# T sums spread over the first turns, a third pair of banks and a second buffer of plain weights

### Which function is being tuned?

```python
row_idx, col_idx = np.triu_indices(NUM_FIELDS, k=1)   # 16 fields, 120 pairs
p = emb_inputs[:, row_idx]                            # 2048 x 120 x 256
q = emb_inputs[:, col_idx]
out = jnp.einsum('bpe,pef->bpf', p, weight) * q + bias
```

### Which lines change?

Stages go from 28 to 26, which pays for a second buffer of plain weights. Units alternate between the two buffers, so rounding weights waits for four halves back instead of two. In turns without a Strassen unit, the first half moves from one pair of banks of `parts` to the other from turn to turn; with `sums` this makes three pairs. The fourth quarter of the first source (tile 1, chunk 1) is issued by ScalarE between the weights of the first and the second pair. The T sums of row 0, all four ahead of the first turn before, are put between other operations of VectorE. The LO part of the next row's second tile goes ahead of VectorE's `multiply_c11`.

```diff
-STAGES = 28
+STAGES = 26
...
+    resting = 0                                   # all_turns
...
-                banks = SUMS if with_a or m == 1 else len(strassens) % 2
+                banks = SUMS if with_a or m == 1 else (len(strassens) + resting) % 2
...
+            resting = 0 if with_a else resting + 1
...
-        w_plain = sbuf("w_plain", [P, 2, CHUNKS, 2, P], F32R)
+        w_plain = sbuf("w_plain", [P, 2, 2, CHUNKS, 2, P], F32R)
...
-            load_row_0(1, 1)                      # SyncE
...
-                    if half.banks != SUMS and half.strassens >= 2:
-                        pe.wait_ge(s_multiplied, 4 * (half.strassens - 1))
+                    if half.banks != SUMS:
+                        user = half.strassens - 1 - (half.strassens - 1 - half.banks) % 2
+                        if user >= 0:
+                            pe.wait_ge(s_multiplied, 4 * (user + 1))
...
-                if half.count >= 2:               # round_weights, ScalarE
-                    act.wait_ge(plain_done, half.count - 1)
-                nc.scalar.copy(w_plain[:, HI, half.m], raw_of(half.unit)[:, half.m::2]).then_inc(w_hi_ready, 1)
+                if half.count >= 4:
+                    act.wait_ge(plain_done, half.count - 3)
+                nc.scalar.copy(w_plain[:, half.unit.n % 2, HI, half.m], raw_of(half.unit)[:, half.m::2]).then_inc(w_hi_ready, 1)
...
-            for n in range(2):                    # ScalarE, head
-                act.dma_start(raw[:, n], wt[:, n]).then_inc(raw_landed[n], 16)
+            act.dma_start(raw[:, 0], wt[:, 0]).then_inc(raw_landed[0], 16)
+            act.dma_start(first(0)[:, 1, tile(1)], x_cols[:, PASS_OF[0], SOURCE_OF[0], 1, tile(1)]
+                          ).then_inc(first_landed[1][1], 16)
+            act.dma_start(raw[:, 1], wt[:, 1]).then_inc(raw_landed[1], 16)
...
             def prepare_row_late(turn):           # VectorE
-                if lowers_next(turn, 1) and lowers_both(turn) and has_t(turn.row):
-                    low_row(turn.row + 1, 1)
                 if sums_t2_t4(turn) and sums_t1_t3(turn):
                     sum_t2_t4(turn.row + 1)
...
-            for t in range(TILES):
-                for c in range(CHUNKS):
-                    low_row_0(t, c)
-            sum_t1_t3(0)
-            sum_t2_t4(0)
+            low_row_0(0, 0)
+            low_row_0(0, 1)
+            low_row_0(1, 0)
+            sum_t(0, T1, first(0)[:, 0, tile(1)], first(0)[:, 0, tile(0)])
+            low_row_0(1, 1)
             for turn in TURNS:
...
                         multiply(turn.halves[0])
+                    if turn is TURNS[1]:
+                        sum_t(0, T3, first(0)[:, 1, tile(1)], first(0)[:, 0, tile(1)])
...
                     multiply(turn.halves[-1])
+                if turn is TURNS[0]:
+                    dve.wait_ge(t_summed[T1], 1)
+                    sum_t(0, T2, first(0)[:, 1, tile(1)], t_raw[:, T1])
+                if turn is TURNS[1]:
+                    dve.wait_ge(t_summed[T2], 1)
+                    sum_t(0, T4, first(0)[:, 1, tile(0)], t_raw[:, T2])
+                if lowers_next(turn, 1) and lowers_both(turn) and has_t(turn.row):
+                    low_row(turn.row + 1, 1)
                 if a:
                     multiply_c11(a, turn.h_c1)
```

More of the change, by code:

```diff
@@ L502, in first_unit @@
                         pe.wait_ge(part, 1)
-                    pe.matmul(banks[0][0], w_plain[:, w, 0, PLAIN_BLOCK[0][c]], x_split[:, 0, x, c, tile(0)],
+                    pe.matmul(banks[0][0], w_plain[:, 0, w, 0, PLAIN_BLOCK[0][c]], x_split[:, 0, x, c, tile(0)],
                               start=k == 0, stop=k == len(order) - 1)
@@ L510, in first_unit @@
                         for w, x in PRODUCTS:
-                            mm = pe.matmul(banks[half.m][t], w_plain[:, w, half.m, PLAIN_BLOCK[half.m][c]],
+                            mm = pe.matmul(banks[half.m][t], w_plain[:, half.unit.n % 2, w, half.m, PLAIN_BLOCK[half.m][c]],
                                            x_split[:, 0, x, c, tile(t)],
@@ L532, in plain @@
                     for w, x in PRODUCTS:
-                        mm = pe.matmul(bank, w_plain[:, w, m, PLAIN_BLOCK[m][c]],
+                        mm = pe.matmul(bank, w_plain[:, u.n % 2, w, m, PLAIN_BLOCK[m][c]],
                                        x_split[:, turn.row % 2, x, c, tile(t)],
@@ L553, in last_plain @@
                         for w, x in PRODUCTS:
-                            mm = pe.matmul(last_bank(k), w_plain[:, w, half.m, PLAIN_BLOCK[half.m][c]],
+                            mm = pe.matmul(last_bank(k), w_plain[:, half.unit.n % 2, w, half.m, PLAIN_BLOCK[half.m][c]],
                                            x_split[:, turn.row % 2, x, c, piece],
@@ L878, in low_weights @@
                 pool.wait_ge(w_hi_ready, half.count + 1)
-                nc.gpsimd.tensor_tensor(w_plain[:, LO, half.m], raw_of(half.unit)[:, half.m::2],
-                                        w_plain[:, HI, half.m].bitcast(F32), ALU.subtract).then_inc(w_lo_ready, 1)
+                nc.gpsimd.tensor_tensor(w_plain[:, half.unit.n % 2, LO, half.m], raw_of(half.unit)[:, half.m::2],
+                                        w_plain[:, half.unit.n % 2, HI, half.m].bitcast(F32), ALU.subtract).then_inc(w_lo_ready, 1)
             def sum_s1_s3_s2(s):
```

### What does the profiler show before the change?

How to read it: one execution, slowest core, us unless ns; L and a number is a source line. 1 busy time by engine, 2 the same in 40 slices (tenths; PEclk the granted TensorE clock), 3 DMA queues, 4 the chain that set the end, 5 groups by cost and what they waited for, 6 DMA issues and landing times.

```text
span 182.3 us, 3253 instructions; the slowest of 8 cores (178.8 to 182.3 us)
## 1 busy us (share of the span) xinstructions
PE 165.6 (91%) x698; PEld 131.6 (72%) x698; DVE 135.5 (74%) x166; ACT 133.6 (73%) x224; POOL 96.8 (53%) x155
## 2 busy tenths in 40 slices
PE   5675899999999979999999999989979999999970
PEld 4353686887688847888888888868858688888860
DVE  1138455998949995999979976886799596887960
ACT  3321568987779669978889989665966979987590
POOL 0221473671223896996968774511199498654100
PEclk9999789999999999999999999999999999999998
DMA  4999999999999999999999999999999943554777
GB/s 83 284 244 360 333 337 351 373 276 356 404 311 289 298 335 320 299 388 252 345 315 340 314 320 321 393 374 343 303 219 393 361 199 131 232 232 180 283 298 165
DMA packets 14563, 54.49 MB, mean 299 GB/s; under 512 B 1744, under 2 KB 2000, under 8 KB 12496
## 3 DMA queue, kind: packets, MB, share of 16 engines
q1 hardware_dynamic: 11232, 38.82, 62.8%
q10 hardware_dynamic: 3312, 15.47, 27.0%
HBM read 22.82 MB, written 31.46 MB: 298 GB/s over the span
## 4 chain that ended last, share of the span: by engine, by line
PE 72%; DVE 8%; issue 6%; DMA 6%; ACT 3%; POOL 1%; SPq 1%; DVEq 0%; ACTq 0%; POOLq 0%
PE parts L562 33%; PE sums L533 26%; PE parts L533 10%; DMA fields<-xt 6%; DVE staged L1014 3%; DVE x_split L964 2%; PE parts L554 1%; DVE t_raw L977 1%; POOL w_plain L879 1%; DVE staged L1018 1%; PE sums L511 1%; ACT staged L872 1%; PE sums L554 1%; SPq L452 1%; DVE t_split L970 1%
## 5 line engine op out<-in xcount | busy, mean ns | idle before, releaser
L533 PE MATMUL sums<-x_split,w_plain 128*128 128x512 f32 x264 | 66.2, 392 | 0.7 <-DVE staged L1014 0.5
L533 PEld LDWEIGHTS sums<-x_split,w_plain 128*128 128x128 f32 x264 | 49.7, 189 | 12.3 <-issue 1.8
L879 POOL TENSOR_TENSOR w_plain<-raw,w_plain 128x256 fp32r<-128x256 f32 x34 | 26.6, 781 | 52.3 <-ACT w_plain L684 52.2
L755 ACT ACTIVATE staged<-staged,biases 128x1024 f32<-128x1024 f32 x32 | 37.0, 1155 | 16.7 <-DVE staged L1014 16.7
L562 PE MATMUL parts<-t_split,w_strassen 128*128 128x512 f32 x156 | 42.4, 391 | 0.3 <-DVE t_split L970 0.2
L1014 DVE TENSOR_TENSOR staged<-sums,fields 128x1024 f32<-128x1024 f32 x23 | 28.1, 1221 | 11.3 <-PE sums L533 11.1
L1018 DVE TENSOR_TENSOR staged<-parts,fields 128x512 f32<-128x512 f32 x52 | 34.6, 685 | 1.5 <-PE parts L562 0.2
L562 PEld LDWEIGHTS parts<-t_split,w_strassen 128*128 128x128 f32 x156 | 29.0, 188 | 7.7 <-issue 1.9
L562 PE MATMUL parts<-x_split,w_strassen 128*128 128x512 f32 x117 | 31.3, 390 | 0.5 <-DVE staged L1014 0.5
L533 PE MATMUL parts<-x_split,w_plain 128*128 128x512 f32 x96 | 25.1, 410 | 3.7 <-DVE staged L1014 1.8
L562 PEld LDWEIGHTS parts<-x_split,w_strassen 128*128 128x128 f32 x117 | 21.9, 188 | 5.4 <-issue 0.8
(11 more groups left out here) (42 smaller groups left out, 168.1 us busy)
## 6 DMA issues: line engine op xcount, KB each, us to landing
out<-staged SPq DMA_DIRECT2D x58, 512.0 KB, 13.1
fields<-xt ACTq DMA_DIRECT2D x12, 1024.0 KB, 13.7
fields<-xt SPq DMA_DIRECT2D x4, 1024.0 KB, 17.3
raw<-wt ACTq DMA_DIRECT2D x11, 256.0 KB, 9.0
fields<-xt SPq DMA_DIRECT2D x4, 256.0 KB, 7.0
fields<-xt SPq DMA_DIRECT2D x2, 512.0 KB, 12.3
raw<-wt SPq DMA_DIRECT2D x4, 256.0 KB, 14.6
out<-staged SPq DMA_DIRECT2D x3, 256.0 KB, 4.3
```

The lines of the kernel that those rows point to most:

```text
L533: mm = pe.matmul(bank, w_plain[:, w, m, PLAIN_BLOCK[m][c]], x_split[:, turn.row % 2, x, c, tile(t)], start=(c == 0 and w == HI and x == HI ...
L755: nc.scalar.activation(two_stages(half.h), two_stages(half.h), ACTF.Identity, bias=bias(half.unit, half.m)).then_inc(biased, 1)
L879: nc.gpsimd.tensor_tensor(w_plain[:, LO, half.m], raw_of(half.unit)[:, half.m::2], w_plain[:, HI, half.m].bitcast(F32), ALU.subtract).then ...
```

### What were the times without the change?

| what | value |
|---|---|
| time, median of 3 runs | 185.69 us (185.09 to 186.19) |
| the profiled execution's own time | 183.85 us |
| span of its slowest core, core 1 | 182.3 us (all cores 178.8 to 182.3) |
| TensorE busy | 165.6 us, 91% of the span, 698 matmuls |
| VectorE, ScalarE, GpSimd busy | 74%, 73%, 53% |
| mean granted TensorE clock of the cores | 0.984 to 0.998 |
| DMA | 54.49 MB, mean 299 GB/s |

### Faster or slower?

Run time went up by 1.5%.

The changed kernel takes 188.41 us (187.95 to 188.90, 4 runs) against 185.69 us before (185.09 to 186.19): the ratio is 1.015 with a 95% interval of 1.0104 to 1.0195. It is slower. The profiled execution took 188.28 us, and its cores' spans are 182.7 to 186.7 us where they were 178.8 to 182.3.

The account below looks back on a forecast made before the run. The prediction took TensorE to bound the kernel nearly everywhere. Head costs of 2.1 + 1.8 + 1.7 = 5.6 us, less 1.2 us for the DMA, left about 4.4 us gained: 181.3 us, range 179.3 to 184.3.

Parts of the forecast that it names:

- the strongest way to be slower: Full DMA queues deliver second fields no earlier; sooner stores and two stages fewer make VectorE wait: near 186.8 us, slower 0.05.
- The gain of the head: At the kernel's start, TensorE's two waits and the lowered clock cost 5.6 us; less 1.2 us, about 4.4 us remain.
- two waits of TensorE: In the head: 2.14 us for the first source's fourth quarter, 1.82 us for banks held until VectorE multiplies after T sums.
- The clock that was to be won back: After the head's pauses the granted clock is 0.79 over 8 us, against 1.00 later: about 1.7 us of lost work.
- The 1.2 us taken off for the DMA: Deduction from the head's gain: first second field lands near 16 us, multiplies can't start much earlier, next fields queue behind.
- The tenths from the extra bank pairs: Later in the kernel, extra bank pairs may give some tenths of the 1.5 idle us in the 120 to 136 stretch.

### Why was the prediction wrong?

The main cause of the measured outcome, 1.5% slower, is the ring of stages cut from 28 to 26. With that one edit alone the kernel before became 2.16% slower (1.0156 to 1.0276), about 4 us. With 28 stages put back, and one buffer of plain weights to make room, the changed kernel was at most slightly faster than before, by 0.5% (ratio 0.9909 to 0.9996). The two ratios, 1.0216 and 0.9953, multiply to 1.017, and 1.015 was measured for the whole change. The prediction forecast 181.3 us, faster, and failed at two steps.

**The two stages fewer.** The sum of the prediction has no term for them. They stand only in its sentence on the strongest way to be slower, with 186.8 us, and slower got a chance of 0.05; 188.41 us was measured. A reason to price them was in its own rows: the DMA share is 1.01 and 1.04 in the stretches that it cites. The changed kernel's page shows a DMA share of 90% or more from about 5 to 145 us. A store then lands late, 25.2 us after its issue in the changed kernel's chain of waits, and the number of stages sets how far VectorE, and TensorE behind it, may run ahead of the stores. The two stages are one pair of 14, but the stores aren't issued in the order of the ring, so the wait moved from a store issued at 88.09 us to one issued at 93.31 us. VectorE's waits on stores rose from 1.2 to 7.1 us per core. On the slowest core TensorE stood still for 3.47 us, and its next 12 matmuls took 4.40 in place of 2.99 us. A full DMA is needed as well: with 26 stages and 2.75 MB less stored in the head, the four cores that ran at a granted clock of 0.98 and more had no wait on stores.

**The gain of the head, 2.1 + 1.8 + 1.7 us less 1.2 for the DMA.** The prediction took two waits of TensorE from one core as costs of the kernel. On that core, core 1, the slowest before, both waits went, and the load that ScalarE issues in turn 13, a fixed place in its list at about 100 us, came at 99.31 instead of 103.64 us: 4.3 us earlier where 4.4 had been forecast. But the two waits stood at full size there alone; of the other seven cores, one had waits of 1.0 and 1.8 us, one of 0.7 us, and the rest none that reached 0.5 us. On six of the eight VectorE waited instead for a second field near 31 us, 1.1 to 4.6 us, which an earlier start of TensorE did not shorten: the mean wait there is 2.1 us before and after, and the mean time of that load is 102.0 us before and 101.9 us after. The time is that of the slowest core, so a gain on one core is worth only its distance to the next, here 182.3 against 182.1 us.

And what core 1 had gained was taken back. VectorE's waits on stores were none on this core before. After, there are 7.3 us, of which 5.86 us are one wait that ends at 115.06 us:

```profile
DVE staged L1019 <- DMA out<-staged: 7.3, 2, 5.9
```

The load of turn 16, about 30 us further in the same list, came at 130.84 us on this core, 1.2 us later than before. The same shows with 28 stages when a 1 MB load is issued a turn later and so out of the head's way: the waits for fields fell from 1.7 to 0.1 us per core, those on stores rose from 2.4 to 3.7 us, and the time hardly moved (0.9967 of before, beside 0.9953 without this edit). In these runs an earlier head mostly came to the stage wait earlier.

How much more the DMA could give is open. It moves 330 GB/s in the 50 us from 70 to 120 us of the changed kernel's slowest core, at a share of 1.00; but at the same share it moves 400 GB/s from 113 to 120 us, so the share does not show the ceiling. The Trainium skill, HBM Reference, section Specifications (TRN2), puts a core's part at about 358 GB/s when both cores of a pair stream; the trace agrees on the mean, with 330 GB/s just below it, and goes above it for these 7 us.

**The smaller steps.** The clock that was to be won back, 1.7 us, is no gain that can be counted on. On core 1 the second turn's 24 matmuls took 7.55 us before and 5.88 us after, so they won the 1.7 us. But the first turn's matmuls on that core lost more: the rows from about 9 us on add up to 6.3 us before and 8.9 us after, with a granted clock of 1.00 and 0.62 from 9 to 17 us. The mean granted clock of its first 27 us fell from 0.94 to 0.87, though its pauses are gone; over the 8 cores it went from 0.955 to 0.938. That the 4.3 us of core 1 come so near to the forecast is therefore in part luck, as the sum did not have this loss. The 1.2 us taken off for the DMA were not measured as a term of their own. The tenths from the extra bank pairs didn't show: from the load of turn 13 to that of turn 16 the changed kernel with 28 stages takes 26.7 us and the kernel before 26.6, though waits on stores that are 1.2 us longer in the whole run may hide them. What the second buffer of plain weights does by itself was not isolated and stays open.

### What carries over to other kernels?

Where the DMA share is 1.0 for most of the span, the buffers between the last engine and the stores are no spare room. Before giving some up, find in the program which store each slot will wait for, and when that store is issued, since stores may leave in another order than the slots are filled. Read a wait on all cores before putting it into a sum, because the slowest core's waits need not be those of the next slowest. For the same reason compare a core before with the same core after, and not the two slowest. And follow an earlier start to the next queue that is full, which may take it back.

### What did the runs show of the hardware?

Two queues share the DMA so that a load on one delays the other's: moving a 1 MB load of ScalarE's queue from about 18 to 24 us took the waits for SyncE's fields near 31 us from 1.7 to 0.1 us per core. The Trainium skill, DMA: Bandwidth & Descriptors, section Queues, rings and completion order, says that each DMA engine takes turns between the queues that have work for it. These 1.6 us fit that, but no run here shows the turns themselves.

A DMA share of 1.0 is not one rate: at shares of 1.00 to 1.03 core 4 moved 297 GB/s before (120 to 136 us) and 400 GB/s after the change (113 to 120 us).

The cores of one execution are not alike: with the same program, the load of turn 13 was issued between 100.24 and 103.64 us before, and between 99.31 and 103.74 us after.
